# Transformer block on eight cores: query weights loaded ahead of the gate section, the section summed in slots 2 to 5

## Chip, cores and metric

The kernel runs on the 8 cores of one Trainium2 chip, one program on all of them with different inputs. No core talks to another. The time is that of the device, in microseconds, from start to end on the slowest core; the median over the runs is compared. One execution was also profiled.

## What is computed

A block with adaptive layer norm: attention with latent queries and keys (32 heads), a residual, a second norm, a linear layer with a low-rank addition, and a residual again. Six modulation sections of 512 columns come from one small matrix product.

```
mod = (silu(c) @ wmod).reshape(c.shape[0], 6, 1, -1)        # sa, ca, ga, sb, cb, gb
ga = (2 * (ga >= 0) - 1) * maximum(abs(ga), 0.25)           # gb likewise
h = layernorm(x) * (1 + ca) + sa
q = (rmsnorm(h @ w_qa, g_qa) @ w_qb) per head: 128 without, 64 with rotation
k_nope, v = rmsnorm(kv[:, :64], g_kva) @ w_kvb per head;  k_rope rotated, shared by the heads
x = x + ga * ((softmax(q k^T * 192**-0.5) @ v) @ w_o)
h = layernorm(x) * (1 + cb) + sb
x = x + gb * (h @ W^T + bias + lora)
```

x is 2 x 512 x 512. Each core takes 128 query tokens and all 512 key tokens of their sequence.

## The kernel before

**Work.** The 32 heads go in slots 0 to 31 (`for i in slots()` on every engine), in 8 groups of 4 heads. Since keys and values come from a latent of 64, the key weights are multiplied into the query weights first: `absorb(g)` makes the combined weights of group g from `wq_in`, 16 narrow matmuls on TensorE. ScalarE copies the high half (`absorbed_high`, `rope_high`), VectorE (`absorbed_low`) and GpSimd (`rope_low`) make the low half, since each product is made of three with rounded parts. `query(g)` makes the queries of a group one group ahead, VectorE rotates them (`rope_query`), TensorE turns them (`turn_query`). In a slot TensorE does `scores(i)`, turns the probabilities of slot i-3 (`turn_probs`), and one part of the group's other work: `weigh_latents`, `values`, `project` of slot i-10. VectorE takes the row maximum, reciprocals and low halves; ScalarE the exponentials and high halves; GpSimd normalises and makes low halves of the output weights.

**Order.** All orders are written out by hand. Each engine runs its instructions in program order and waits on semaphores. `absorb(2)` and `absorb(3)` stand in slots 0 and 1; `ABSORBED_IN` says that groups 4, 5, 6 and 7 are absorbed at the end of slots 3, 5, 11 and 15. ScalarE's `rope_high(5)` stands at the end of slot 4, ahead of the exponential of slot 5.

**Loads.** SyncE issues every transfer, in one queue (lines 271 to 331). Of one group, `load_wq(g)` moves 512 KB of `wq_in` and 256 KB of `rope_in`; `load_wo(g)` moves 256 KB of `wv_in` and 1,024 KB of `wo_in`; `load_mod(section, n)` moves four of 256 KB into `wm`, after n sums are done. There are three buffers for the query weights, so `load_wq(g)` from group 3 on waits for `absorb(g-3)` and for `rope_low(g-3)`. While SyncE waits, nothing behind it is issued.

**Modulation.** The sections of the first norm are summed early. The other four go through `wm`: each is a sum of four products of 512 columns (`sum_chunk`, lines 662 to 667), made on VectorE at the slots that `SUMMED_IN` names; -2 and -1 stand for two places ahead of slot 0, one before `absorbed_low(0)` and one between `norm_keys(0)` and `norm_keys(1)`. TensorE adds over the partitions (`mod_rows`, line 348) at the end of slot `GATE_A_AT`; ScalarE takes the absolute value (line 1109), and VectorE finishes the gate in three steps (`finish_gate`) at the slots in `GATE_STEPS`. The first step stands between the reciprocal and the maximum of its slot.

Of the kernel before, what the change touches and what calls it, by code (L numbers as in the profile page):

```python
# [23 lines left out]
SHIFT_A, SCALE_A, GATE_A, SHIFT_B, SCALE_B, GATE_B = range(SECTIONS)  # L24
# [16 lines left out]
ABSORBED_IN = {3: 4, 5: 5, 11: 6, 15: 7}  # L41


GATE_A_AT, GATE_B_AT = 6, 19

GATE_STEPS = (7, 10, 14), (20, 22, 27)

SUM_AT = {GATE_A: 0, SHIFT_B: 1, GATE_B: 2, SCALE_B: 0}

SUMMED_IN = {GATE_A: (-2, -1, 0, 0), SHIFT_B: (10, 11, 11, 12), GATE_B: (15, 15, 18, 18), SCALE_B: (23, 26, 30, 31)}  # L50


def build(nc, x, c_col, w_lat, g_lat_q, g_lat_k, wq_pack, rope_pack, wv_pack, wo_pack, w_mod,
# [8 lines left out]
    with ctx:  # L62
# [203 lines left out]
        def wait_count(eng, semaphore, count):  # L266
            if count > 0:
                eng.wait_ge(semaphore, count)

        @block.sync  # L270
        def _(sp):
            def load_wq(g):
                if g >= RAW_WQ:

                    sp.wait_ge(absorbed, g - RAW_WQ + 1)
                    sp.wait_ge(rope_lo_ready, 2 * (g - RAW_WQ + 1))
                sp.dma_start(wq_in[:, g % RAW_WQ], wq_pack[g]).then_inc(ld_wq[g], 16)
                sp.dma_start(rope_in[:, g % RAW_WQ], rope_pack[g]).then_inc(ld_rw[g], 16)

            def load_wo(g):  # L280
                if g >= 2:

                    sp.wait_ge(v_done, g - 1)
                    sp.wait_ge(wo_lo_ready, GH * (g - 1))
                sp.dma_start(wv_in[:, g % 2], wv_pack[g]).then_inc(ld_wvo[g], 16)
                sp.dma_start(wo_in[:, g % 2], wo_pack[g]).then_inc(ld_wvo[g], 16)

            def load_mod(section, sections_before):

                wait_count(sp, mod_summed, sections_before)  # L290
                for k in range(HC):
                    sp.dma_start(wm[:, k, :], w_mod[section, :, k, :]).then_inc(ld_mod[section][k], 16)

            sp.dma_start(c_in[:, :], c_col).then_inc(ld_c, 16)
            sp.dma_start(x_own[:, :], x[0:P, :]).then_inc(ld_x[0], 16)
            sp.dma_start(ident[:, :], ident_in).then_inc(ld_ident, 16)
            for place, section in enumerate((SCALE_A, SHIFT_A)):
                for k in range(HC):
                    sp.dma_start(wm_a[:, place, k, :], w_mod[section, :, k, :]).then_inc(ld_mod[section][k], 16)  # L299
            for t in range(1, KT):  # L300
                sp.dma_start(x_rest[:, t - 1, :], x[t * P:(t + 1) * P, :]).then_inc(ld_x[t], 16)
            sp.dma_start(w_l[:, :, 0:QR], w_lat[:, :, 0:QR]).then_inc(ld_lat_q, 16)
            sp.dma_start(w_l[:, :, QR:LAT], w_lat[:, :, QR:LAT]).then_inc(ld_lat_k, 16)
            load_wq(0)
            sp.dma_start(gq[:, :], g_lat_q).then_inc(ld_gain, 16)
            sp.dma_start(gk[:, :], g_lat_k.partition_broadcast(P)).then_inc(ld_gain, 16)
            sp.dma_start(ropek[:, :, :, :], rope_k).then_inc(ld_rope, 16)
            sp.dma_start(ropeq[:, :, :], rope_q).then_inc(ld_rope, 16)
            load_mod(GATE_A, 0)
            for g in range(1, RAW_WQ):  # L310
                load_wq(g)
            load_wq(3)
            load_wo(0)
            load_wq(4)
            load_wo(1)
            for g in range(5, G):
                load_wq(g)
            for g in range(2, G):

                if g <= 4:  # L320
                    load_mod((SHIFT_B, GATE_B, SCALE_B)[g - 2], g + 1)
                load_wo(g)
                if g == 5:
                    sp.dma_start(bias_b[:, :], bias.partition_broadcast(P)).then_inc(ld_bias, 16)
                    sp.dma_start(lora_a_sb[:, :, :], lora_a).then_inc(ld_lora, 16)
                    sp.dma_start(lora_b_sb[:, :], lora_b).then_inc(ld_lora, 16)
                    sp.dma_start(lora_w_sb[:, :], lora_w).then_inc(ld_lora, 16)
                    sp.dma_start(w_ffn_sb[:, :, :], w_ffn).then_inc(ld_ffn, 16)
            for k, cols in enumerate(PIECES):
                sp.wait_ge(y_ready, k + 1)  # L330
                sp.dma_start(out[:, cols], y[:, cols]).then_inc(stored, 16)
            sp.wait_ge(stored, 16 * len(PIECES))

        @block.tensor
        def _(pe):
# [48 lines left out]
            def turn_query(g, half=0):  # L384
                count, heads, _, bank = query_part(g, half)
                pe.wait_ge(q_roped, count)
                for h in range(heads.start, heads.stop):
                    last = turn(bank[:, h * P:(h + 1) * P], qs[:, h, :], ident[:, :])  # L388
                last.then_inc(qt_done, 1)
# [254 lines left out]
        def _(dve):  # L644
# [17 lines left out]
            def sum_chunk(place, rows, k, cols=slice(0, H)):  # L662

                total = mod_sum[:, place, cols]
                if k == 0:
                    return v.tensor_scalar(total, rows, s_col[:, 0:1], None, ALU.mult)
                return v.scalar_tensor_tensor(total, rows, s_col[:, k:k + 1], total, ALU.mult, ALU.add)  # L667
# [73 lines left out]
            def query_low(g, half=0):  # L741
                count, _, cols, bank = query_part(g, half)
                dve.wait_ge(q_hi_ready, count)
                v.tensor_tensor(q_lo[:, g % 2, cols], bank[:, cols], q_hi[:, g % 2, cols].bitcast(fp32),
                                ALU.subtract).then_inc(q_lo_ready, 1)

            def sum_sections(i):

                for n, (section, summed_in) in enumerate(SUMMED_IN.items()):
                    for k in range(HC):  # L750
                        if summed_in[k] != i:
                            continue
                        dve.wait_ge(ld_mod[section][k], 16)
                        if k == 0 and section == SCALE_B:

                            dve.wait_ge(gate_ready, 1)
                        if k > 0:
                            dve.wait_ge(chunk_summed, (HC - 1) * n + k)
                        sum_chunk(SUM_AT[section], wm[:, k, :], k).then_inc(chunk_summed if k < HC - 1 else mod_summed, 1)
# [13 lines left out]
                                mod_col[:, 1, c:c + 1], ALU.mult, ALU.add).then_inc(rest_dve, 1)  # L773

            dve.wait_ge(mod_done, 1)
            sum_sections(-2)

            absorbed_low(0)
            for j, (hi, lo) in enumerate(((qa_hi, qa_lo), (qb_hi, qb_lo))):
# [3 lines left out]
            def norm_keys(k):  # L783

                tiles, _, lat = key_half(k)
                sums = slice(1 + 2 * k, 3 + 2 * k)
                dve.wait_ge(k_nrm, k + 1)
                link(v.tensor_scalar(nrm[:, sums], nrm[:, sums], KVR ** -0.5, EPS_RMS, ALU.mult, ALU.add))
                link(v.reciprocal(rms[:, sums], nrm[:, sums]))
                for t in range(2):  # L790
                    last = v.scalar_tensor_tensor(kp[:, 2 * k + t, 0:KVR], lat[:, t, 0:KVR],
                                                  rms[:, 1 + 2 * k + t:2 + 2 * k + t], gk[:, :], ALU.mult, ALU.mult)
                last.then_inc(kp_ready, 1)
# [6 lines left out]

            dve.wait_ge(ld_rope, 32)
            norm_keys(0)
            sum_sections(-1)
            norm_keys(1)
            rope_query(0, 0)
            keys_low(0)
# [5 lines left out]
            def finish_gate(kind, step):  # L812

                gate, size = gates[:, kind, :], mod_sum[:, SUM_AT[(GATE_A, GATE_B)[kind]], :]
                if step == 0:
                    dve.wait_ge(gate_abs, kind + 1)
                    v.tensor_scalar(gate, (o_bank, v_bank)[kind][:, :], 0.0, 2.0, ALU.is_ge,
                                    ALU.mult).then_inc(extra_copied, 1)
                elif step == 1:
                    v.tensor_scalar(size, size, 0.25, None, ALU.max).then_inc(gate_size, 1)  # L820
                else:
                    dve.wait_ge(extra_copied, kind + 1)
                    dve.wait_ge(gate_size, kind + 1)
                    v.scalar_tensor_tensor(gate, gate, -1.0, size, ALU.add, ALU.mult).then_inc(gate_ready, 1)

            def finish_gates(i, steps):
                for kind in range(2):
                    for step in steps:
                        if GATE_STEPS[kind][step] == i:
                            finish_gate(kind, step)  # L830
# [467 lines left out]
```

## Time and profile before

| | us |
|---|---|
| median of 3 runs | 163.84 (162.89 to 165.14) |
| profiled execution | 164.11 |
| its span, slowest core (0) | 161.9 |
| spans of the 8 cores | 157.6 to 161.9 |
| TensorE matmuls busy, core 0 | 147.4 (91%) |
| VectorE busy | 124.9 (77%) |
| ScalarE busy | 101.5 (63%) |
| GpSimd busy | 89.0 (55%) |
| moved by DMA | 27.48 MB |

A row of the timeline has the start, the length, the engine and line, the operation, output<-inputs and shape, a count, and in brackets the idle time just ahead with what ended it. Names carry no buffer number: `ps` is any of eight PSUM banks. PE is TensorE, DVE VectorE, ACT ScalarE, POOL GpSimd, SPq the SyncE queue.

### The profile page before, as it was taken

How to read it: one execution, taken by the hardware profiler on the slowest of the kernel's cores; microseconds unless marked ns; L12 is line 12 of the kernel's file. 1: busy time of each engine (PE TensorE's matmuls, PEld its weight loads, DVE VectorE, ACT ScalarE, POOL GpSimd, SP SyncE). 2: the span in 40 equal slices, each digit the busy share in tenths (PEclk: the TensorE clock that was granted, in tenths of full speed). 3: DMA queues.
4: the chain of work that ended last, by engine and by line, in shares of the span. 5: the costliest groups of instructions: out<-in, count | busy, mean ns of one | idle time of the engine just before them, and what ended most of it. 6: DMA issues, size and time to landing. Idle time of an engine off the chain costs nothing.

```text
span 161.9 us, 2700 instructions; the slowest of 8 cores (157.6 to 161.9 us)
## 1 busy us (share of the span) xinstructions
PE 147.4 (91%) x879; PEld 126.5 (78%) x879; DVE 124.9 (77%) x267; ACT 101.5 (63%) x236; POOL 89.0 (55%) x93
## 2 busy tenths in 40 slices
PE   7659999589896999899999999999999999999594
PEld 7649899578685778688788887888887887788593
DVE  1276656968986748999999799899799897689801
ACT  6350457457783749878777686888787977760300
POOL 1010013735784655776685965867758887379600
PEclk9995579999999599999999999999999999999789
DMA  2999879999998940053458000964988035000002
GB/s 5 194 381 264 278 201 284 243 310 309 310 316 270 233 179 4 0 188 136 115 176 300 0 2 11 312 265 164 288 323 293 38 95 229 0 0 4 0 2 65
DMA packets 11726, 27.48 MB, mean 170 GB/s; under 512 B 1728, under 2 KB 3392, under 8 KB 10560
## 3 DMA queue, kind: packets, MB, share of 16 engines
q1 hardware_dynamic: 11712, 27.30, 53.8%
q8 instruction: 7, 0.11, 0.3%
q14 instruction: 7, 0.06, 0.1%
HBM read 27.04 MB, written 0.26 MB: 169 GB/s over the span
## 4 chain that ended last, share of the span: by engine, by line
PE 53%; DMA 13%; SPq 12%; DVE 12%; ACT 4%; issue 3%; POOL 2%; DVEq 0%
PE ps L508 8%; DMA rope_in<-in_rope_pack 8%; PE ps L494 7%; DMA wq_in<-in_wq_pack 6%; PE ps L522 4%; PE ps L537 4%; PE ps L478 4%; PE ps L481 3%; PE ps L484 3%; PE ps L539 3%; PE ps L538 3%; SPq L299 3%; PE ps L637 2%; PE ps L388 2%; DVE mod_sum L667 2%
## 5 line engine op out<-in xcount | busy, mean ns | idle before, releaser
L1195 POOL TENSOR_TENSOR wo_lo<-wo_in,wo_hi 128x512 fp32r<-128x512 f32 x29 | 37.8, 1306 | 14.6 <-ACT wo_hi L1056 14.6
L1203 POOL TENSOR_TENSOR probs<-probs,row_rec 128x512 f32<-128x512 f32 x25 | 26.0, 1042 | 19.7 <-DVE row_rec L836 19.3
L1094 ACT ACTIVATE probs<-ps,neg_max 128x512 f32<-128x512 f32 x32 | 22.1, 690 | 8.1 <-DVE neg_max L868 7.5
L845 DVE TENSOR_TENSOR pt_lo<-ps,pt_hi 128x512 fp32r<-128x512 f32 x32 | 21.9, 686 | 3.6 <-ACT pt_hi L1076 3.2
L868 DVE TENSOR_REDUCE neg_max<-ps 128x1 f32<-128x512 f32 x32 | 21.8, 681 | 3.2 <-PE ps L484 3.1
L1076 ACT ACTIVATE pt_hi<-ps 128x512 fp32r<-128x512 f32 x32 | 19.2, 600 | 8.1 <-PE ps L494 7.4
L1056 ACT ACTIVATE wo_hi<-wo_in 128x512 fp32r<-128x512 f32 x32 | 20.0, 631 | 0.6 <-DMA wo_in<-in_wo_pack 0.6
L494 PEld LDWEIGHTS ps<-ident,probs 128*128 128x128 f32 x128 | 16.2, 142 | 5.0 <-DVE probs L839 0.7
L494 PE MATMUL ps<-ident,probs 128*128 128x128 f32 x128 | 19.6, 277 | 0.2 <-DVE pt_lo L845 0.2
L478 PE MATMUL ps<-kt_hi,q_hi 128*128 128x512 f32 x32 | 14.3, 447 | 0.4 <-ACT kt_hi L1036 0.4
L1162 POOL TENSOR_TENSOR wl<-rope_in,wh 128x256 fp32r<-128x256 f32 x8 | 5.9, 735 | 16.0 <-ACT wh L982 16.0
L667 DVE SCALAR_TENSOR_TENSOR mod_sum<-wm,s_col,mod_sum 128x512 f32<-128x512 f32 x12 | 13.7, 1140 | 0.4
L394 PE MATMUL ps<-ones 128*128 128x128 f32 x66 | 12.6, 360 | 1.0 <-POOL eps_ln L1152 1.0
L537 PE MATMUL ps<-wo_hi,v_lo 128*128 128x512 f32 x28 | 12.3, 439 | 1.0 <-issue 1.0
L481 PE MATMUL ps<-kt_hi,q_lo 128*128 128x512 f32 x32 | 12.9, 402 | 0.0
L484 PE MATMUL ps<-kt_lo,q_hi 128*128 128x512 f32 x32 | 12.8, 401 | 0.0
L394 PEld LDWEIGHTS ps<-ones 128*128 128x128 f32 x66 | 11.6, 268 | 1.0 <-POOL eps_ln L1152 1.0
L355 PEld LDWEIGHTS ps<-wq_in 128*128 128x128 f32 x64 | 8.1, 191 | 4.9 <-DMA wq_in<-in_wq_pack 2.0
L355 PE MATMUL ps<-wq_in 128*128 128x64 f32 x64 | 8.3, 272 | 3.9 <-DMA wq_in<-in_wq_pack 3.9
L539 PE MATMUL ps<-wo_hi,v_hi 128*128 128x512 f32 x28 | 11.0, 394 | 0.0
L538 PE MATMUL ps<-wo_lo,v_hi 128*128 128x512 f32 x28 | 11.0, 393 | 0.0
L508 PE MATMUL ps<-pt_lo,kc 128*128 128x512 f32 x32 | 9.3, 412 | 0.0
(164 smaller groups left out, 335.0 us busy)
## 6 DMA issues: line engine op xcount, KB each, us to landing
wo_in<-in_wo_pack SPq DMA_DIRECT2D x8, 1024.0 KB, 6.2
wq_in<-in_wq_pack SPq DMA_DIRECT2D x8, 512.0 KB, 10.2
wm<-in_w_mod SPq DMA_DIRECT2D x16, 256.0 KB, 6.9
wm_a<-in_w_mod SPq DMA_DIRECT2D x8, 256.0 KB, 7.4
rope_in<-in_rope_pack SPq DMA_DIRECT2D x8, 256.0 KB, 10.4
wv_in<-in_wv_pack SPq DMA_DIRECT2D x8, 256.0 KB, 3.5
w_ffn_sb<-in_w_ffn SPq DMA_DIRECT2D x1, 1024.0 KB, 10.2
x_rest<-in_x SPq DMA_DIRECT2D x3, 256.0 KB, 10.3
```

Source lines behind the costliest of these rows:

```text
L394: mm(bank[:, 0:P], ones[:, :], ones[:, :], start=True, stop=True)
L478: mm(bank[:, :], q_hi[:, g % 2, cols], kt_hi[:, :], start=True, stop=False)
L494: last = turn(t_bank[i % 2][:, j * P:(j + 1) * P], probs[:, i % PROBS, j * P:(j + 1) * P], ident[:, :])
L508: last = mm(pv_bank[:, :], kc[:, j, :], part[:, g % 2, j].rearrange("p h q -> p (h q)"), start=(part is pt_hi and j == 0), stop=(part is p ...
L537: mm(o_bank[:, :], lo[:, cols], wo_hi[:, r, :], start=(m == 0), stop=False)
L845: v.tensor_tensor(pt_lo[:, g % 2, :, h, :], t_bank[i % 2][:, :].rearrange("p (j q) -> p j q", q=P), pt_hi[:, g % 2, :, h, :].bitcast(fp32) ...
L868: v.reduce_max(neg_max[:, i % PROBS:i % PROBS + 1], s_bank[i % 2][:, :], AX_X, negate=True).then_inc(max_ready, 1)
L1056: a.activation(wo_hi[:, m % WO_RING, :], wo_in[:, m // GH % 2, m % GH, :], ACT.Copy).then_inc(wo_hi_ready, 1)
L1076: a.activation(pt_hi[:, g % 2, :, h, :], t_bank[i % 2][:, :].rearrange("p (j q) -> p j q", q=P), ACT.Copy).then_inc(t_hi_ready, 1)
L1094: a.activation(probs[:, i % PROBS, :], s_bank[i % 2][:, :], ACT.Exp, bias=neg_max[:, i % PROBS:i % PROBS + 1], accum_out=row_sum[:, i % PR ...
L1195: gp.tensor_tensor(wo_lo[:, m % WO_RING, :], wo_in[:, m // GH % 2, m % GH, :], wo_hi[:, m % WO_RING, :].bitcast(fp32), ALU.subtract).then_ ...
L1203: gp.tensor_tensor(probs[:, n % PROBS, :], probs[:, n % PROBS, :], row_rec[:, n % PROBS:n % PROBS + 1].broadcast_to((P, S)), ALU.mult).the ...
```

## The change

The gate section is loaded behind the query weights of groups 1, 2 and 3, and group 4's query weights ahead of the first output weights. The section's four products move from places -2, -1, 0, 0 to slots 2, 3, 4, 5; the sum over partitions from slot 6 to 7, and the first gate step from slot 7 to 8.

```diff
-GATE_A_AT, GATE_B_AT = 6, 19
+GATE_A_AT, GATE_B_AT = 7, 19
-GATE_STEPS = (7, 10, 14), (20, 22, 27)
+GATE_STEPS = (8, 10, 14), (20, 22, 27)
-SUMMED_IN = {GATE_A: (-2, -1, 0, 0), SHIFT_B: ...
+SUMMED_IN = {GATE_A: (2, 3, 4, 5), SHIFT_B: ...
...
-            load_mod(GATE_A, 0)
             for g in range(1, RAW_WQ):
                 load_wq(g)
             load_wq(3)
+            load_mod(GATE_A, 0)
+            load_wq(4)
             load_wo(0)
-            load_wq(4)
             load_wo(1)
...
             dve.wait_ge(mod_done, 1)
-            sum_sections(-2)
...
             norm_keys(0)
-            sum_sections(-1)
             norm_keys(1)
```

SyncE's queue, from the load of the rotation tables to the second output weights, as one piece of the difference; `wm` is the gate section, `wq_in` and `rope_in` the query weights, `wv_in` and `wo_in` the value and output weights.

```order
 L308 DMA ropeq<-in_rope_q 128x128
-L292 DMA wm<-in_w_mod 128x512 x4
 L277 DMA wq_in<-in_wq_pack 128x1024
 L278 DMA rope_in<-in_rope_pack 128x512
```

```order
+L292 DMA wm<-in_w_mod 128x512 x4
+L277 DMA wq_in<-in_wq_pack 128x1024
+L278 DMA rope_in<-in_rope_pack 128x512
 L285 DMA wv_in<-in_wv_pack 128x512
 L286 DMA wo_in<-in_wo_pack 128x2048
-L277 DMA wq_in<-in_wq_pack 128x1024
-L278 DMA rope_in<-in_rope_pack 128x512
```

The four transfers of `wm` leave the place ahead of group 1 and stand behind group 3 (first piece, second piece); group 4's two transfers change places with the first output weights.

VectorE in slots 2 to 4 of the changed kernel. `neg_max` is the row maximum of a slot, `pt_lo` the low half of turned probabilities.

```order
L866 TENSOR_REDUCE neg_max<-ps 128x1
L721 TENSOR_TENSOR wl<-ps,wh 128x4x64
L723 TENSOR_TENSOR wh<-ps,wh 64x4x64
L666 TENSOR_SCALAR mod_sum<-wm,s_col 128x512
L834 RECIPROCAL row_rec<-row_sum 128x1
L744 TENSOR_TENSOR q_lo<-ps,q_hi 128x512
L866 TENSOR_REDUCE neg_max<-ps 128x1
L843 TENSOR_TENSOR pt_lo<-ps,pt_hi 128x4x128
L667 SCALAR_TENSOR_TENSOR mod_sum<-wm,s_col,mod_sum 128x512
```

Each of slots 2 to 5 now ends with one product of the section (`mod_sum`); before, none stood between slots 1 and 9, and two ended slot 0.

TensorE around slots 7 and 8, as one piece of the difference; `ps<-kt` are the scores of a slot, `mod_sum,ones` the sum of the section over the partitions.

```order
 L508 MATMUL ps<-pt_hi,kc 128x512 x4
+L478 MATMUL ps<-kt_hi,q_hi 128x512
+L481 MATMUL ps<-kt_hi,q_lo 128x512
+L484 MATMUL ps<-kt_lo,q_hi 128x512
+L494 MATMUL ps<-ident,probs 128x128 x4
+L508 MATMUL ps<-pt_lo,kc 128x512 x4
 L348 MATMUL ps<-mod_sum,ones 128x512
```

The sum over the partitions stood ahead of the scores of slot 7 and now stands behind that slot's work.

## Rows read from the trace of the kernel before

**Rows 1.** Cores: span, then mean granted TensorE clock

```profile
core 0: 161.9 us, clock 0.947
...
core 3: 161.8 us, clock 0.947
...
core 6: 157.8 us, clock 0.957
```

**Rows 2.** Timeline of TensorE, core 0, 32 to 68 us

```profile
32.38 1.10 PE L355 MATMUL ps<-wq_in 128*128 128x64 f32 x8 [1.75 <-DMA wq_in<-in_wq_pack]
...
35.32 0.47 PE L478 MATMUL ps<-kt_hi,q_hi 128*128 128x512 f32 x1 [0.42 <-ACT kt_hi L1036]
...
44.42 1.08 PE L355 MATMUL ps<-wq_in 128*128 128x64 f32 x8 [0.75 <-DMA wq_in<-in_wq_pack]
...
51.15 1.08 PE L355 MATMUL ps<-wq_in 128*128 128x64 f32 x8 [1.41 <-DMA wq_in<-in_wq_pack]
...
57.08 1.02 PE L348 MATMUL ps<-mod_sum,ones 128*128 128x512 f32 x2
...
60.00 0.40 PE L478 MATMUL ps<-kt_hi,q_hi 128*128 128x512 f32 x1
...
67.04 0.47 PE L537 MATMUL ps<-wo_hi,v_lo 128*128 128x512 f32 x1 [0.59 <-issue]
```

**Rows 3.** Timeline of the SyncE queue, core 0: `rope_in` 3, `wq_in` 4 and 5, next section

```profile
26.58 0.66 SPq L278 DMA_DIRECT2D rope_in<-in_rope_pack  x1
...
36.33 0.33 SPq L277 DMA_DIRECT2D wq_in<-in_wq_pack  x1
...
41.89 0.33 SPq L277 DMA_DIRECT2D wq_in<-in_wq_pack  x1
...
50.56 2.06 SPq L292 DMA_DIRECT2D wm<-in_w_mod  x4
```

**Rows 4.** Issue to landing, core 0: `wq_in` issued at 41.89, then `rope_in` at 26.58

```profile
DMA to landing us min/median/max: 9.1/9.1/9.1
...
DMA to landing us min/median/max: 12.3/12.3/12.3
```

**Rows 5.** Timeline of TensorE, core 3: `absorb(5)` and the gate product

```profile
49.87 1.08 PE L355 MATMUL ps<-wq_in 128*128 128x64 f32 x8 [0.35 <-DMA wq_in<-in_wq_pack]
...
54.61 1.02 PE L348 MATMUL ps<-mod_sum,ones 128*128 128x512 f32 x2
```

**Rows 6.** Timeline of TensorE, core 6: `absorb(5)`

```profile
47.53 1.08 PE L355 MATMUL ps<-wq_in 128*128 128x64 f32 x8 [0.22 <-DMA wq_in<-in_wq_pack]
```

**Rows 7.** Stretches of core 0: length, PE, PEld, DVE, ACT, POOL busy, clock, DMA, GB/s

```profile
28.00:32.00 4.00, 2.63 (x24) 2.40 (x22) 3.79 (x15) 1.99 (x12) 3.44 (x8) 1.00 0.94 235
32.00:36.00 4.00, 3.20 (x25) 2.71 (x26) 2.54 (x9) 1.98 (x7) 1.21 (x2) 1.00 0.99 301
...
44.00:48.00 4.00, 3.58 (x27) 3.15 (x28) 3.42 (x8) 3.55 (x11) 3.34 (x4) 1.00 0.97 313
...
52.00:56.00 4.00, 4.00 (x23) 3.23 (x22) 2.50 (x6) 2.92 (x8) 2.13 (x3) 0.62 0.99 236
```

**Rows 8.** Timelines of VectorE, ScalarE and GpSimd, core 0

```profile
33.28 0.29 DVE L739 TENSOR_TENSOR qs<-ps,q_sin 128x128 f32<-128x128 f32 x1
...
58.77 0.69 DVE L817 TENSOR_SCALAR gates<-ps 128x512 f32<-128x512 f32 x1 [2.18 <-ACT mod_sum L1109]
...
66.26 0.68 DVE L851 TENSOR_TENSOR v_lo<-ps,v_hi 128x512 fp32r<-128x512 f32 x1
...
68.11 1.56 DVE L666 TENSOR_SCALAR mod_sum<-wm,s_col 128x512 f32<-128x512 f32 x1
...
51.73 0.63 ACT L982 ACTIVATE wh<-rope_in 128x512 fp32r<-128x512 f32 x1 [2.69 <-DMA rope_in<-in_rope_pack]
...
34.71 0.73 POOL L1162 TENSOR_TENSOR wl<-rope_in,wh 128x256 fp32r<-128x256 f32 x1 [2.97 <-ACT wh L982]
```

**Rows 9.** Products of a section on VectorE, core 0: duration ns min/median/max, starts

```profile
L667 DVE SCALAR_TENSOR_TENSOR mod_sum<-wm,s_col,mod_sum x12: 742/975/1804, 29.6 to 133.2; 128x512 f32<-128x512 f32 x12
```

## Prediction before the run

> **What bounds the kernel now.** I read the clock and span of all cores first, then the chain of work that ended last, then TensorE's timeline, then the SyncE queue. The slowest cores are 0 and 3, at 161.9 and 161.8 us, and core 6 is 4 us quicker [rows 1]. TensorE is busy 91% of the span, and from 53 to 130 us it has hardly an idle moment; so what counts is every stall of TensorE before that stretch. On core 0 there are four that the change can touch: 1.75 us at 32.38 for the query weights of group 1, 0.75 us at 44.42 for group 4, 1.41 us at 51.15 for group 5, and 0.59 us at 67.04 [rows 2].
>
> Which of them sets the time? Group 5's weights were issued at 41.89 [rows 3] and landed 9.1 us later, at 51.0 [rows 4]; `absorb(5)` began at 51.15. On core 3 it began at 49.87, on core 6 at 47.53, each after a wait for the same transfer [rows 5, 6]. From there to the end of the span it is 161.9 - 51.15 = 110.8 us on core 0, 161.8 - 49.87 = 111.9 on core 3 and 157.8 - 47.53 = 110.3 on core 6. The cores end at a nearly fixed distance behind this one landing, whatever they waited for earlier. And the landing is a matter of bytes: between 32 and 52 us the 16 DMA engines are busy nearly all the time, 99% at 301 GB/s in 32 to 36 us and 97% at 313 in 44 to 48 [rows 7]. The transfer was issued 9 us before it landed, so it stood behind others.
>
> **The change, part by part.**
>
> *The reordering of the queue.* Four transfers of 256 KB (the gate section) move behind the query weights of groups 1 to 3, and 768 KB (group 4) move ahead of the 1,280 KB of the first output weights. Nothing is added. Up to and including group 5 the same bytes are moved. Group 1 then lands earlier by what the 1,024 KB took: at the 235 GB/s of 28 to 32 us that is 4.4 us, at the 313 of 44 to 48 us 3.3 [rows 7], so about 28.4 instead of 32.4. Group 4 stood behind 1,280 KB of output weights: at 313 GB/s 4.2 us, so it lands near 40.2 instead of 44.4, where TensorE's wait for it ended [rows 2]. The landing of group 5 does not move: 51.0.
>
> *What TensorE gains at its start.* Group 1 is in time, so slot 0 waits for the next latest thing: the rotated second half of the first queries, `qs`, which VectorE ended at 33.28 + 0.29 = 33.57 [rows 8]. `scores(0)` began at 35.32 [rows 2]; it can begin near 33.9, about 1.4 us earlier. With the 0.75 us before `absorb(4)` that is 2.1 us by slot 3.
>
> *What VectorE pays.* Four products of 512 columns leave the stretch before slot 1 and stand in slots 2 to 5. Such a product took 742 to 1,804 ns, median 975 [rows 9]. Two leave slot 0, 1.5 us by the lower end; three come in before `absorb(5)`, 2.2 to 5.4 us, 2.9 by the median. TensorE loses at most the difference, 0.7 to 3.9 us, 1.4 by the median, and I take the median. The fourth stands in slot 5 behind `probs_low(2)`, which itself waits for ScalarE's rope copy at 51.73 [rows 8], and VectorE later idles 2.18 us ahead of the gate step [rows 8], which covers it.
>
> *Where the gain goes.* TensorE was ready for `absorb(5)` at 51.15 - 1.41 = 49.74. It would be ready 2.1 - 1.4 = 0.7 us earlier by these values (2.1 - 0.7 = 1.4 earlier at the best, 3.9 - 2.1 = 1.8 later at the worst, 51.5), and then stands until 51.15. So the wait grows from 1.41 to some 2.1 us, and slot 6 starts where it did. Sum up to here: 0 on core 0, with 0 and +0.4 as ends.
>
> *The gate section one slot later.* Before, its product stood at the end of slot 6, and VectorE's first gate step at the head of slot 7, where it idled 2.18 us for it [rows 8] with `query_low(2)` and the maximum of slot 7 queued behind. That lag shows on TensorE at 67.04: 0.59 us of idle before the first output projection, which needs `v_lo`, ended by VectorE at 66.26 + 0.68 = 66.94. With the product in slot 7, the maximum of slot 7 no longer stands behind it, and the step in slot 8 is due 58.77 - 57.08 = 1.69 us after the product starts, now 60.00 - 1.02 = 59.0 [rows 2, 8]: near 60.7. Between the two VectorE has the maximum and the low half of slot 7, some 1.4 us, done by then; so it is ahead of its old place by about what it idled less what it idles anew. I take it that `v_lo` comes 0.6 us earlier. TensorE gains the 0.59, and nothing it does changes in length: -0.6; the ends are 0 and -0.6, as there is no more idle at that place. TensorE stays busy behind it, so the gain holds to the end.
>
> *The next section.* `load_mod(SHIFT_B)` waits for the gate sum. It was issued at 50.56 [rows 3]; now it is issued after slot 5's product, some 2.5 us behind the rope copy of 51.73, so near 54.3, 3.7 us later. Even with the 12.3 us of the slowest landing in rows 4 it is there by 67; its first use is at 68.11 [rows 8]. Hidden; without that cover each us late would be one on VectorE.
>
> *The clock.* Core 0's granted clock is 0.62 in 52 to 56 us and 1.00 in the three other stretches [rows 7]: it fell to 1.2 GHz for part of it, after the 1.41 us of idle and an `absorb` of narrow matmuls. From `absorb(5)` to the gate product core 0 took 57.08 - 51.15 = 5.93 us, core 3 took 54.61 - 49.87 = 4.74 [rows 2, 5]. The fall costs 1.2 us. Core 3 had waited only 0.35 us there. The change makes this wait longer on every core, so core 3 comes near core 0's case; part of the slow time may lie in the wait itself. I take 0.9 for it, between 0 and 1.2. The Trainium skill, "TensorE: Matmul & The Clock Gate", section "HAM oscillation — how this bites in real kernels", says that a wait for the next slice of weights lets the engine be throttled again, and that the next tile then starts cold; by that the fall comes on every core. The trace agrees for core 0 at 51 us and not at 32 us, where 1.75 us of idle was followed by a clock of 1.00 [rows 2, 7].
>
> *The sum.* Core 0, which has paid for the clock: 161.9 - 0.6 = 161.3. Core 3: 161.8 - 0.6 + 0.9 = 162.1, and it is the slowest then. That is +0.2 on the span. The profiled execution took 164.11 us for a span of 161.9, and the median of the three runs is 163.84; so the profiled run would be 164.3 and the median about 164.0.
>
> **The rivals.**
>
> *The gain stays (faster).* Group 5 lands earlier as well, because the queue moves the regrouped bytes quicker, and the 2.1 us of the start carry through. For it speaks that 28 to 32 us ran at only 235 GB/s. Against it: those bytes are still moved, only later. It would give 163.8 - 2.1 - 0.6 = 161.1. It decides if group 5 lands more than 1.5 us earlier on core 0.
>
> *The queue runs dry (slower).* SyncE now stands at group 4 before it has issued any output weights. That wait is for `rope_low(1)` on GpSimd, which was free from 34.71 - 2.97 = 31.74 on and took 36.33 - 34.71 = 1.6 us to the issue [rows 3, 8]; so group 4 is issued at 33.4 at the earliest. Ahead of it the bytes issued last until 26.58 + 12.3 = 38.9 on core 0 [rows 3, 4], 5.5 us later. It decides if group 4 is issued after about 37, when what is left no longer covers the start of a transfer. Each us of gap would come on the landing of group 5 and on the time: one to two us give 165 to 166. The margin speaks against it.
>
> *VectorE becomes the bound of slots 2 to 5.* With products at 1.8 us TensorE reaches `absorb(5)` at 51.5, 0.4 late, or over 1 us late where a core's weights land earlier, as on core 6, which has 4 us to give. It gives 163.5 to 164.5, within the forecast's range.
>
> *No fall of the clock.* Then the slot-7 gain alone is seen: 163.2.
>
> **How the numbers follow.** The forecast (landing unmoved, clock falls on a core that had been spared): 0.50. The same without the fall: 0.25. VectorE's products, 0.08. Queue dry: 0.08. Gain stays: 0.09. The likeliest time is 164.0. The three runs of before lie 162.89 to 165.14, so a median of the forecast case lies within about 1 us of its value; with the case without the fall and half of the dry queue the range is 162.2 to 165.6. Two per cent, about what a measurement of this kernel can tell from no change, are 3.3 us. Faster than 160.6 takes the first rival and more: 0.04. Slower than 167.1 takes a gap of over 3 us: 0.04. Same: 0.92.
>
> **What would show it.** Right if, in the trace of the changed kernel, group 1 lands near 28 to 30 us with no wait at `absorb(1)`; no wait at `absorb(4)`; group 5 lands at 47 to 51 us and the wait at `absorb(5)` is 1.5 to 3 us; VectorE's step on the gate comes in slot 8 and the idle before the first projection shrinks from 0.59 to near 0; more cores with a lower clock between 50 and 58 us. Wrong if group 5 lands more than 1 us off, if SyncE issues group 4 later than 37 us, if TensorE waits at `absorb(5)` for nothing, or if the gap at the first projection stays.

## The result, and the profile of the changed kernel

The changed kernel took 167.64 us (median of 4 runs, 166.78 to 168.76), the kernel before, run beside it, 164.19. The ratio is 1.022, 95% interval 1.012 to 1.032: slower, by an interval that is clear of 1 but not of the 2% that can be told from no change. The forecast was 164.0 with a range to 165.6, so it missed. The experiments ran on other chips, where the kernel before took 163.1 to 165.6 us; they are compared by the ratio to it. The ratios leave disturbed runs out, so they need not be the quotient of two medians.

The profiled execution took 168.76 us. Spans and clocks by core, with the busy time of core 4 from the page:

```profile
core 0: 161.8 us, clock 0.958
...
core 3: 165.8 us, clock 0.938
core 4: 166.6 us, clock 0.928
core 5: 165.8 us, clock 0.948
...
core 7: 157.2 us, clock 0.967
```

```profile
PE 148.7 (89%) x879; PEld 127.8 (77%) x879; DVE 124.8 (75%) x267; ACT 100.9 (61%) x236; POOL 88.3 (53%) x93
```

Core 0 is where it was [rows 1]; cores 3, 4 and 5 are now at 166. So core 0 shows what the change does, and core 4 what sets the time. TensorE on core 0, the places of [rows 2] and the gate product:

```profile
29.99 1.00 PE L355 MATMUL ps<-wq_in 128*128 128x64 f32 x8
...
33.05 0.48 PE L478 MATMUL ps<-kt_hi,q_hi 128*128 128x512 f32 x1
...
41.97 1.10 PE L355 MATMUL ps<-wq_in 128*128 128x64 f32 x8 [0.52 <-DVE wh L723]
...
50.75 1.08 PE L355 MATMUL ps<-wq_in 128*128 128x64 f32 x8 [3.44 <-DMA wq_in<-in_wq_pack]
...
58.80 1.02 PE L348 MATMUL ps<-mod_sum,ones 128*128 128x512 f32 x2
...
66.15 0.47 PE L537 MATMUL ps<-wo_hi,v_lo 128*128 128x512 f32 x1 [0.44 <-issue]
```

`absorb(1)` waits for nothing, `scores(0)` starts 2.3 us earlier, `absorb(4)` 2.4 us earlier; some 0.5 us of both is that `absorb(0)` itself starts at 24.1 us and not at 24.6. Nearly all of it goes into the wait at `absorb(5)`, 3.44 us in place of 1.41, and this core comes out even. Core 0 had the longest wait at `absorb(1)` before; three of the eight cores had none, and in the mean over the cores `absorb(4)` comes only 1.1 us earlier behind `absorb(0)`. The same two places on core 4:

```profile
53.96 1.94 PE L355 MATMUL ps<-wq_in 128*128 128x64 f32 x8 [5.04 <-DMA wq_in<-in_wq_pack]
55.83 1.12 PE L358 MATMUL ps<-wq_in 128*64 128x64 f32 x8
56.88 0.80 PE L478 MATMUL ps<-kt_hi,q_hi 128*128 128x512 f32 x1
...
71.19 0.47 PE L537 MATMUL ps<-wo_hi,v_lo 128*128 128x512 f32 x1 [0.44 <-issue]
```

and on core 7, the one core that is quick:

```profile
48.52 1.07 PE L355 MATMUL ps<-wq_in 128*128 128x64 f32 x8 [2.34 <-DMA wq_in<-in_wq_pack]
...
62.67 0.47 PE L537 MATMUL ps<-wo_hi,v_lo 128*128 128x512 f32 x1 [0.44 <-issue]
```

From `absorb(5)` to the first output projection, the same work, is 62.67 - 48.52 = 14.15 us on core 7 and 71.19 - 53.96 = 17.23 on core 4. The granted clock says why. Two-microsecond stretches of core 4 (columns as in [rows 7]):

```profile
28.00:30.00 2.00, 2.00 (x21) 2.00 (x20) 1.76 (x6) 1.41 (x9) 0.92 (x3) 1.00 0.47 88
...
50.00:52.00 2.00, 0.00 (x0) 0.00 (x0) 1.93 (x7) 0.00 (x0) 1.04 (x1) 0.82 0.95 332
52.00:54.00 2.00, 0.04 (x1) 0.07 (x1) 0.06 (x1) 0.00 (x0) 0.00 (x0) 0.50 1.03 370
54.00:56.00 2.00, 2.00 (x10) 1.88 (x11) 0.36 (x1) 1.51 (x3) 0.00 (x0) 0.50 0.63 249
56.00:58.00 2.00, 2.00 (x11) 1.69 (x12) 1.06 (x3) 0.92 (x4) 0.86 (x1) 0.50 0.10 40
```

TensorE is idle for 5 us and works at 1.2 GHz (clock 0.50) at least until 58. In the first of these rows the queue moves only 88 GB/s. One such row does not yet show a gap: the kernel before, with far more issued, has one on this core too,

```profile
30.00:32.00 2.00, 1.24 (x12) 1.00 (x10) 1.69 (x9) 0.98 (x5) 1.49 (x4) 1.00 0.81 106
```

but over 26 to 34 us it moves 266 GB/s there in the mean, and the changed kernel 190. Stretches of core 0, to be set beside [rows 7]:

```profile
28.00:32.00 4.00, 4.00 (x39) 3.79 (x37) 2.94 (x15) 2.13 (x10) 3.07 (x8) 1.00 0.97 221
...
36.00:40.00 4.00, 4.00 (x29) 3.34 (x28) 2.51 (x8) 3.83 (x11) 2.46 (x3) 1.00 1.01 208
44.00:48.00 4.00, 3.31 (x19) 2.53 (x17) 3.94 (x8) 2.83 (x8) 2.86 (x4) 1.00 1.06 324
52.00:56.00 4.00, 4.00 (x20) 3.26 (x19) 3.16 (x7) 2.73 (x8) 1.80 (x3) 0.57 0.71 234
```

SyncE's queue on core 0: group 3, the gate section, group 4, the second output weights, group 5, the next section.

```profile
25.73 0.33 SPq L277 DMA_DIRECT2D wq_in<-in_wq_pack  x1
...
26.76 1.93 SPq L292 DMA_DIRECT2D wm<-in_w_mod  x4
32.94 0.33 SPq L277 DMA_DIRECT2D wq_in<-in_wq_pack  x1
...
35.21 0.49 SPq L286 DMA_DIRECT2D wo_in<-in_wo_pack  x1
39.58 0.33 SPq L277 DMA_DIRECT2D wq_in<-in_wq_pack  x1
...
54.00 1.75 SPq L292 DMA_DIRECT2D wm<-in_w_mod  x4
```

Group 5 is issued 2.3 us earlier than in [rows 3] and takes 11.0 us to land on core 0 and 12.6 on core 4, instead of the 9.1 of [rows 4]: issued earlier, it lands no sooner. The first of these two lines is core 0's, the second core 4's:

```profile
DMA to landing us min/median/max: 11.0/11.0/11.0
```

```profile
DMA to landing us min/median/max: 12.6/12.6/12.6
```

### The profile page after: what moved, and what is told of

It is laid out like the page before. It is cut to its first block, busy times and chain, and to the rows that moved or that the text cites. A ratio compares the mean times of both kernels' runs of the same rounds, so it can differ in the third digit from the quotient of the medians.

```text
span 166.6 us, 2700 instructions; the slowest of 8 cores (157.2 to 166.6 us)
## 1 busy us (share of the span) xinstructions
PE 148.7 (89%) x879; PEld 127.8 (77%) x879; DVE 124.8 (75%) x267; ACT 100.9 (61%) x236; POOL 88.3 (53%) x93
## 4 chain that ended last, share of the span: by engine, by line
PE 63%; DMA 14%; DVE 9%; SPq 5%; issue 3%; ACT 3%; POOL 1%
PE ps L508 9%; DMA wq_in<-in_wq_pack 8%; PE ps L494 7%; DMA w_l<-in_w_lat 7%; PE ps L522 4%; PE ps L478 4%; PE ps L481 4%; PE ps L484 4%; PE ps L537 4%; PE ps L539 3%; PE ps L538 3%; SPq L299 3%; PE ps L355 3%; PE ps L637 3%; PE ps L398 2%
## 5 line engine op out<-in xcount | busy, mean ns | idle before, releaser
L667 DVE SCALAR_TENSOR_TENSOR mod_sum<-wm,s_col,mod_sum 128x512 f32<-128x512 f32 x12 | 14.1, 1173 | 0.3
L355 PE MATMUL ps<-wq_in 128*128 128x64 f32 x64 | 9.1, 289 | 5.6 <-DMA wq_in<-in_wq_pack 5.0
L355 PEld LDWEIGHTS ps<-wq_in 128*128 128x128 f32 x64 | 8.9, 208 | 6.3 <-issue 5.2
L537 PE MATMUL ps<-wo_hi,v_lo 128*128 128x512 f32 x28 | 12.3, 439 | 1.1 <-issue 1.1
L508 PE MATMUL ps<-pt_hi,kc 128*128 128x512 f32 x32 | 9.7, 426 | 0.0
```

The lines of the kernel that those rows point to most:

```text
L355: mm(bank[:, h * P:h * P + KVR], wq_in[:, g % RAW_WQ, h, 0:P], wq_in[:, g % RAW_WQ, h, QR:WQ_COLS], start=True, stop=True)
L508: last = mm(pv_bank[:, :], kc[:, j, :], part[:, g % 2, j].rearrange("p h q -> p (h q)"), start=(part is pt_hi and j == 0), stop=(part is p ...
```

## The experiments

Fifteen runs. Each is one edit of the changed kernel, or of the kernel before where that is said; all compute the whole block. The profiled executions are compared by a sum that closes on every core: the time to `absorb(5)`, from there to the first projection, and the rest. Means over the eight cores, in us, worked out from TensorE's timelines and, for the landing, from the last of the 16 DMA engines to complete:

```
                       absorb(0) group 5  wait at   absorb(5) to  to TensorE's
                       starts    landed   absorb(5) projection    end
before                   24.7     49.3     0.6        14.9         93.0
changed                  24.4     51.1     3.7        16.0         93.1
 again (e5)              23.8     49.4     2.6        16.3         93.4
 third (e12)             24.0     49.7     2.7        16.1         93.6
e1 old queue order       24.6     50.1     0.6        14.7         93.5
e2 gate before group 3   24.2     50.4     3.1        15.7         92.9
e6 group 4 alone         23.8     49.8     1.7        15.9         93.3
e7 gate section alone    23.9     48.5     0.8        14.5         93.0
e3 wait filled           24.8     50.9     1.2        14.5         93.9
e9 four buffers          24.0     48.9     1.8        15.3         93.3
e14 both                 24.5     49.5     0.4        14.1         93.0
e11 before, filled       23.7     48.1     0.0        14.6         93.3
e13 group 5 earlier      23.8     44.8     0.0        15.3         93.3
e15 before, the same     24.3     45.1     0.0        14.6         93.3
```

e4 and e8 absorb group 5 at another place and are left out; e10 is the kernel of e13. The last column moves by at most 1 us. What a change costs is mostly in the landing and in the column beside the last.

**Which half of the change costs.**

e1: the queue in its old order, only the section's products and gate moved. e2: the gate section one place further ahead.

```diff
+            load_mod(GATE_A, 0)
             for g in range(1, RAW_WQ):
                 load_wq(g)
             load_wq(3)
-            load_mod(GATE_A, 0)
-            load_wq(4)
             load_wo(0)
+            load_wq(4)
```

and for e2

```diff
-            load_wq(3)
             load_mod(GATE_A, 0)
+            load_wq(3)
             load_wq(4)
```

> The changed kernel with only SyncE's queue put back as before (gate section ahead of group 1, first output weights ahead of group 4); the four products stay in slots 2 to 5 and the gate product in slot 7. Theory A (the queue: SyncE stands at group 3 with too little issued, engines idle, group 5 lands late): no DMA pause at 27 to 30 us, group 5 lands at 47.4 to 51 us again, wait at absorb(5) 0 to 1.5 us, time 163.5 to 164.5. Rival B (VectorE's products in slots 2 to 5 are what costs): time stays at 166.8 to 168.8. Rival C (the adjacent output weights spread the engines' ends): same as A.

> The changed kernel with the gate section issued behind group 2 and ahead of group 3, so that SyncE stands at group 3 with 2.5 MB issued and not 1.5. Group 1 and 2 still first, group 4 still ahead of the output weights. Theory A (queue dry at group 3): the pause goes, mean landing of group 5 over the cores comes back from 51.2 to about 49.5 us; the wait at absorb(5) stays near 2 us as TensorE is still early, so some cores still fall to 1.2 GHz; time 165.0 to 166.3. Rival C (adjacent output weights make group 5 late): landing stays at 51, time 167 to 168. Rival D (only the clock matters, the landing of this profile was chance): time 167 to 168 with the clock as low.

Measured: e1 1.003 (0.997 to 1.010), e2 1.012 (1.003 to 1.020). The cost is in the order of the queue; the four products on VectorE in slots 2 to 5 cost at most the 1% that e1's interval leaves. e2 covers only the wait of group 3, and most of the loss stays: group 5 lands at 50.4 us, where 49.5 was expected.

e5 is the changed kernel again, e6 it with the gate section back ahead of group 1, e7 it with group 4 back behind the first output weights.

```diff
+            load_mod(GATE_A, 0)
             for g in range(1, RAW_WQ):
...
             load_wq(3)
-            load_mod(GATE_A, 0)
```

and for e7

```diff
-            load_wq(4)
             load_wo(0)
+            load_wq(4)
```

> The changed kernel itself once more, beside the other three and the kernel before, to have its landing of group 5, its clock and its spans from a second trace and more runs. Expected by every theory: 1.5 to 2.5% above the kernel before, mean span of the eight cores 1.5 to 2.2 us above it, all four or more cores at 1.2 GHz for some time between 50 and 60 us, wait at absorb(5) 2.3 us or more.

> Half of the reordering: the gate section stays ahead of group 1, and group 4's weights go ahead of the first output weights; products in slots 2 to 5 and gate product in slot 7 as in the changed kernel. Theory (a longer wait at absorb(5) is what costs, through the clock after it, and TensorE's early start makes it longer): here the start is as late as before and only the 0.5 to 1.3 us at absorb(4) go into the wait, so it is 1 to 2.2 us, the clock falls on some cores, mean span 0.3 to 1.0 us above before. Rival (moving group 4 is what makes group 5 late): group 5 lands at 51 us, time as the changed kernel, 1.5 us or more above.

> The other half: the gate section goes behind groups 1 to 3, and group 4's weights stay behind the first output weights. Theory: TensorE starts 1 to 1.5 us earlier, waits again at absorb(4), now 1.5 to 3 us, and less at absorb(5), 1 to 2 us; the clock falls where both waits are near each other; mean span 0.8 to 1.8 us above before. Rival (moving group 4 is what costs): as before.

Measured: e5 1.016 (1.005 to 1.027), e6 1.024 (1.010 to 1.037), e7 1.002 (0.997 to 1.007). So the half that costs is group 4 ahead of the first output weights. e6 also shows what the gate section's move buys: without it the waits at `absorb(1)` are back, up to 2.97 us on core 3, and there the clock falls at 34 us already. Stretches of core 3 of e6:

```profile
34.00:36.00 2.00, 1.83 (x8) 1.31 (x7) 1.23 (x4) 1.72 (x6) 1.78 (x4) 0.57 0.41 162
36.00:38.00 2.00, 2.00 (x10) 1.86 (x8) 1.40 (x3) 1.84 (x3) 0.26 (x1) 0.50 0.58 103
38.00:40.00 2.00, 2.00 (x12) 1.67 (x12) 0.16 (x1) 0.28 (x2) 1.04 (x1) 0.50 0.98 333
```

**The wait and the clock.**

e3 puts eight rounds of idle matmuls ahead of `absorb(5)`; e4 absorbs group 5 in slot 7.

```diff
+                    if i == 5:
+                        keep_warm(8)
                     absorb(ABSORBED_IN[i])
```

and for e4

```diff
-ABSORBED_IN = {3: 4, 5: 5, 11: 6, 15: 7}
+ABSORBED_IN = {3: 4, 7: 5, 11: 6, 15: 7}
```

> The changed kernel with eight extra 128-column matmuls into an idle bank ahead of absorb(5), some 2 us of work inside the wait of 2.3 to 5 us. Theory E (the wait costs twice, since the clock falls to 1.2 GHz after it): granted clock above 0.9 in 50 to 58 us on most cores, absorb(5) to slot 7 back from 6 to 7.8 us to about 5.2, time 165.3 to 166.5. Rival (the landing alone is the cost): 167.3 to 168.

> The changed kernel with absorb(5) moved from the end of slot 5 to the end of slot 7 on all engines, its queries being needed in slot 16 only. If the landing of group 5 at absorb(5) is what holds the kernel back (2.3 to 5 us of wait and the clock after it): no wait there, clock stays, the start's gain of 2 us carries through, time 160.5 to 162.5. If the bound is elsewhere (VectorE in slots 2 to 8): 164 to 166.

Measured: e3 0.995 (0.990 to 1.001), e4 0.995 (0.989 to 1.001). In e3 group 5 still lands at 50.9 and six cores still wait over 1 us for it; nearly the whole loss is gone all the same. How much of it exactly is less sure than the intervals say. e1 to e4 ran beside one another on one chip, and their means, taken as for the ratios, are 164.4, 167.0, 164.6 and 164.5 us: e3 and e4 stand where e1 does, with the old order, and e2 1.6% above. On core 0 the clock, 0.57 in 52 to 56 us above, is now:

```profile
50.00:52.00 2.00, 1.31 (x12) 1.24 (x13) 0.74 (x2) 0.62 (x2) 0.05 (x1) 1.00 1.00 326
52.00:54.00 2.00, 2.00 (x18) 1.68 (x16) 1.47 (x4) 1.93 (x7) 0.00 (x0) 1.00 0.91 266
54.00:56.00 2.00, 1.75 (x9) 1.31 (x8) 1.94 (x5) 1.79 (x5) 1.89 (x3) 1.00 0.77 236
```

e4 has no wait at `absorb(5)`, and a new one in its place: VectorE makes the rotated queries late. Core 0, the row of TensorE's timeline, then the stretch around it, with VectorE busy 3.93 of 4 us:

```profile
51.66 0.66 PE L388 MATMUL ps<-ident,qs 128*128 128x128 f32 x4 [2.06 <-DVE qs L739]
```

```profile
48.00:52.00 4.00, 1.94 (x15) 1.52 (x14) 3.93 (x9) 1.98 (x5) 2.03 (x3) 1.00 0.98 330
```

e8 moves the products out of that stretch as well, to slots 5, 6, 7 and 7, and the gate to slot 8; e11 fills the wait in the kernel before, as a control; e12 is the changed kernel a third time.

```diff
-ABSORBED_IN = {3: 4, 5: 5, 11: 6, 15: 7}
+ABSORBED_IN = {3: 4, 7: 5, 11: 6, 15: 7}
-GATE_A_AT, GATE_B_AT = 7, 19
+GATE_A_AT, GATE_B_AT = 8, 19
-GATE_STEPS = (8, 10, 14), (20, 22, 27)
+GATE_STEPS = (9, 10, 14), (20, 22, 27)
-SUMMED_IN = {GATE_A: (2, 3, 4, 5), ...
+SUMMED_IN = {GATE_A: (5, 6, 7, 7), ...
```

> absorb(5) in slot 7 as in the fourth run, and the four products of the gate section moved on to slots 5, 6, 7, 7, the gate product to slot 8, the first gate step to slot 9. In the fourth run TensorE waited 2.06 us in slot 6 for VectorE, which was without a pause from 43 to 54 us with three products in it. If that is the next bound: the wait falls under 0.8 us, the first projection starts 1 to 2 us earlier than in the fourth run, time 162.5 to 163.8 where the kernel before has 165.6 on this kind of chip. If not: as the fourth run, 0.5% under before.

> The kernel before with the same eight extra matmuls ahead of absorb(5) as in the third run. Its wait there is 0 to 1.4 us, so most of their 2 us come on top and the clock had little to lose. Theory (the third run gained because the changed kernel's clock fell after its longer wait): no gain here, 0.3 to 1% slower than before. Rival (the extra matmuls help any version): faster by 0.5% or more.

> The changed kernel a third time, for the comparison with the three others on the same chip: 1.5 to 2.3% over before, mean span of the cores 1.5 to 2 us over it.

Measured: e8 0.997 (0.991 to 1.002), e11 1.011 (0.993 to 1.030), e12 1.014 (0.997 to 1.032). In e8 the wait for VectorE falls from 2.06 to 0.54 us on core 0, as expected, but the time is no better than in e4; what holds it then was not followed up. e11 says that the idle matmuls are no gain by themselves; they pay only where there is a long wait to fill. Its interval is wide.

**The gap in the queue.**

e9 gives the query weights a fourth buffer in the same order, so group 3 waits for nothing and group 4 for `absorb(0)`, long done; e10 also puts group 5 ahead of the second output weights.

```diff
-RAW_WQ = 3
+RAW_WQ = 4
...
-            load_wq(3)
```

and in e10 besides

```diff
             load_wo(0)
+            load_wq(5)
             load_wo(1)
-            for g in range(5, G):
+            for g in range(6, G):
```

> The changed kernel, its order of transfers and of work untouched, with four buffers for the query weights where it had three. SyncE then waits at group 4 for absorb(0) and not for absorb(1), so it issues group 4 and the output weights near 28 us and not 33 to 34.6. Theory (moving group 4 ahead of the first output weights leaves the engines dry at its gate, and that makes group 5 late): no pause between the gate section and group 4, group 5 lands 1.2 to 1.6 us earlier than in the changed kernel, wait at absorb(5) 1 to 2.5 us, time 0.5 to 1.5% under the changed kernel, within 1% of before. Rival (not the gate but the neighbourhood of the two output weights makes group 5 late): landing and time as the changed kernel.

> As the ninth run, and group 5 issued ahead of the second output weights. If the landing of group 5 sets the end: it comes 4 us earlier still, no wait at absorb(5), no fall of the clock; TensorE is then held by VectorE's products in slots 2 to 5 as in the fourth run. Time 1 to 2% under the changed kernel and at or under the kernel before. If the bound is elsewhere: as the ninth run.

Measured: e9 1.012 (1.007 to 1.017), e10 0.989 (0.974 to 1.004). In e9 SyncE has issued both output weights by 28.92 us on core 4, where the changed kernel issued the second at 37.24:

```profile
26.20 0.62 SPq L286 DMA_DIRECT2D wo_in<-in_wo_pack  x1
...
28.92 0.82 SPq L286 DMA_DIRECT2D wo_in<-in_wo_pack  x1
31.89 0.33 SPq L277 DMA_DIRECT2D wq_in<-in_wq_pack  x1
```

The median one of the 16 DMA engines (mean over the cores) ends group 4's `wq_in` 1.4 to 1.5 us after the gate section in e9, e13 and e14, which is the time of its bytes, and 2.1 to 2.6 us after it in the three executions of the changed kernel. From `rope_in` 2 to `wq_in` 3, the same number of bytes, it takes 1.8 to 1.9 us in those three and 2.3 to 2.8 in the changed kernel. So the queue stood dry on most engines for 0.6 to 1.1 us at group 4, and for 0.4 to 1.0 at group 3. Counted from `absorb(0)`, group 5 lands at 25.6 to 26.8 us in the changed kernel, at 24.9 in e9 and at 24.6 in the kernel before and in e7.

The same steps in three other runs say which gap counts. e7 has only the one at group 3 (2.6 us there, 1.7 at group 4) and lands as early as the kernel before; e2 and e6 have only the one at group 4 (2.1 and 3.5 us) and land at 26.2 and 26.1. So it is the gap at group 4. It is not all that moves the landing: e1 has neither gap and lands at 25.5 us, on the chip where e2 lands at 26.2. Why was not tried.
In e9 the time followed only in part (1.012): in the profiled execution core 0 still waits 4.39 us and then runs at 1.2 GHz for a time, 16.9 us to the projection, while the cores with waits under 1.4 us take 14.1 to 14.8. Beside e12, on the same chip, e9 took 164.2 us against 165.7.

Still open then was whether the clock is all that is left, and whether the best version is one. e13 is e10 again; e14 is e9 with the wait filled as in e3; e15 is the kernel before with only `load_wq(5)` ahead of `load_wo(1)`.

> Four query-weight buffers, group 5 ahead of the second output weights, once more beside the kernel before. If the loss was the late landing of group 5 and what TensorE's wait for it does to the clock, this kernel has neither, and keeps part of the 2 us gained at the start: ratio 0.985 to 0.995, no wait at absorb(5) on any core. If the first measurement (0.989) was chance: 0.997 to 1.01.

> Four buffers (no gap in the queue), the order of the changed kernel, and eight idle turns of matmuls ahead of absorb(5). If the change costs by two things, the gap in the queue and the clock after the wait, both are gone here: ratio 0.985 to 1.0, and a mean granted clock near 0.955 on all cores. If the matmuls only delay absorb(5), or the four-buffer kernel's 1.012 has another cause: 1.005 to 1.02.

> The kernel before with one thing moved: group 5 ahead of the second output weights, three buffers as before. If one landing sets the end of every core in the kernel before too, this takes TensorE's wait at absorb(5) away and gives up to 1.4 us: ratio 0.990 to 0.997. If the gain of the best version needs the gap closed and the gate section late: 0.997 to 1.005, with the waits at absorb(1) and absorb(4) unchanged.

Measured: e13 0.993 (0.990 to 0.996), e14 0.997 (0.993 to 1.002), e15 0.996 (0.991 to 1.001). In e14 the stretch to the projection is 14.1 to 14.2 us on all eight cores, in e9 14.1 to 16.9: the rest was the clock. e13, 161.2 us, is 0.7% faster than the kernel before, by an interval clear of 1 though not of 2%, and so faster than both kernels. Its TensorE on core 4:

```profile
46.56 1.00 PE L355 MATMUL ps<-wq_in 128*128 128x64 f32 x8
...
49.91 0.66 PE L388 MATMUL ps<-ident,qs 128*128 128x128 f32 x4 [0.40 <-DVE qs L739]
...
53.33 1.19 PE L508 MATMUL ps<-pt_lo,kc 128*128 128x512 f32 x4 [0.59 <-DVE pt_lo L843]
```

No wait for weights; VectorE is the bound of slots 5 and 6 now, for 0.4 + 0.59 us. `absorb(5)` comes 1.8 us earlier behind `absorb(0)` than in the kernel before, in the mean over the cores; the stretch behind it is 15.3 us in place of the 14.7 of the cores whose clock held, and by the ratio some 1.1 us reach the end. Most of e13's gain may come without the change, as e15's 0.996 says; the two intervals overlap, so how much the change adds to it was not settled.

## Why the prediction was wrong

**Right:** one landing sets the end. In both kernels the distance from `absorb(5)` to the first projection and the rest are nearly fixed unless the clock falls (e13 shows that VectorE stretches it too, once TensorE no longer waits), and what is won ahead of the landing becomes waiting. `absorb(1)` and `absorb(4)` wait for no weights; `scores(0)` begins at 33.05 where 33.9 was forecast, `absorb(4)` 2.4 us earlier where 2.1 was. The next section stays hidden, issued at 54.00 (54.3 forecast).

**"The landing of group 5 does not move: 51.0" failed.** On core 0 it did not, but over the cores it moved from 24.6 to between 25.6 and 26.8 us behind `absorb(0)`. The same bytes are moved, but the queue has two places where SyncE stands and little is left queued ahead of the next issue: at group 3, which the gate section had covered, and at group 4, which the output weights had. The second is the one that costs. That was the rival "the queue runs dry", given 0.08. Its mechanism was right and its deciding point wrong. Group 4 was issued at 32.94 on core 0 and 34.58 on core 4, well before 37. The 5.5 us of margin were the issue set against 26.58 + 12.3 = 38.9, a landing in the *kernel before* [rows 4], and a landing is that of the last of 16 engines. In that same execution the first engine had ended the transfer at 34.52 us on core 0 and the median one at 35.48. In the changed kernel the same bytes, now with the gate section last, were ended at 34.04 by the first engine, 35.25 by the median one and 35.85 by the last: group 4's issue was 1.1 us ahead of the first and 2.3 ahead of the median, and not 5.5. In the mean over the cores the first ended at 34.3 us and the last at 36.6. And the start of a transfer, which the prediction left without a size, is long here: from its issue to the median engine's end group 4 took 4.0 us in e6 and 4.2 to 4.5 in the changed kernel, 1.5 of them for its bytes. That leaves an estimated 2.5 to 3.0 us of start, with 1.6 to 2.3 of them covered in the changed kernel. The Trainium skill, "DMA: Bandwidth & Descriptors", section "Queues, rings and completion order", says that a copy is spread over up to 16 rings, each worked off in its own order; by that an engine can be dry while another still has bytes of the transfer in front. The trace agrees, with 2.3 us between those two engines.

**The clock was sized by one row.** The fall was priced 0.9 us on core 3, between 0 and 1.2, from core 0's own, with a wait of 2.1 us. The waits were 2.3 to 5.0 us, and 1.2 was no top. To the projection it is 14.2 us with the clock up (core 7) and 15.4 to 17.2 on the seven others: 1.2 to 3.1 us. In the kernel before only core 0 paid, 15.9 against 14.6 to 14.8. Filling the wait takes it away, on six of eight cores in e3 and on all in e14. The rule of the Trainium skill that the prediction cited ("TensorE: Matmul & The Clock Gate", "HAM oscillation — how this bites in real kernels"), by which the work behind a wait for weights starts cold, came nearer: it did on seven of eight cores.

**The gate one slot later** shows as 0.3 us of idle time, not 0.6: the stall at the projection is 0.44 where it was 0.59, and one of 0.17 in slot 10 is gone. With the clock up the whole stretch is 14.15 us where it was 14.7, so the edit may be worth up to 0.5; the rest of that has no row. `v_lo` was not the only thing late. VectorE's gate step stands at 60.48 (60.7 forecast) and now idles 0.44 us ahead of it, where it idled 2.18 [rows 8]:

```profile
60.48 0.69 DVE L815 TENSOR_SCALAR gates<-ps 128x512 f32<-128x512 f32 x1 [0.44 <-ACT mod_sum L1107]
...
65.37 0.68 DVE L849 TENSOR_TENSOR v_lo<-ps,v_hi 128x512 fp32r<-128x512 f32 x1
```

**VectorE's products** were priced at 1.4 us. That term vanishes into the wait either way; e4 and e13 show it as soon as the wait is gone.

**The sum redone.** From core 0 before to core 4 after: `absorb(0)` starts 1.15 us later (a core's own start, and not the change), group 5 is 1.66 us later from there, the stretch to the projection is 17.23 - 15.89 = 1.34 longer, and the rest 0.5: 4.7, as the spans say. In the mean over the cores, counted from `absorb(0)`, `absorb(5)` comes 2.1 us later (0.9 and 1.0 in the repeats e5 and e12), and the stretch behind it is 1.1 us longer (1.4 and 1.3), though the gate's move took 0.3 to 0.5 off it. The clock has a third to two thirds of the loss; the share varies from one execution to the next.

The first rival, a faster landing, is out, and so is VectorE as the bound of this kernel.

## What to carry to other kernels

Time won ahead of a wait for a transfer is lost in the wait, and a longer wait also costs the clock behind it: price the stretch behind a stall at both clocks, on every core, before calling an exchange even. When a transfer that SyncE has to wait for is moved ahead in an in-order queue, ask when the *first* and the median DMA engine finish what is issued ahead of it, in the new order, and not when the last one lands; here the issue had to come some 3 us before the median engine's end. The cure was to take the wait of SyncE away (a fourth buffer) and to load what is waited for ahead of what is not.

## What was unexpected in the hardware

The busy share of the DMA engines does not show a half-empty queue: on core 0 it was 0.97 while the rate was 221 GB/s, and 1.01 at 208 GB/s, against 324 at 1.06. A single rate does not show it either: the kernel before moved 235 GB/s in 28 to 32 us on core 0 [rows 7], with group 3 and the first output weights all issued by 28. What told the gap was the step of the median engine from one transfer to the next.

Waits of like length end at either clock: core 7 of the changed kernel waited 2.34 us and took 14.2 us to the projection, while in e5 a core that waited 1.70 took 15.5 and one that waited 2.34 took 16.9. What decides between them was not tried.
